# Latent attention with a gated output on eight cores: narrower value tiles, a rearranged first stage and an output projection partly drawn forward

**Profiler page.** How to read it: one execution, slowest core, us unless ns; L and a number is a source line. 1 busy time by engine, 2 the same in 40 slices (tenths; PEclk the granted TensorE clock), 3 DMA queues, 4 the chain that set the end, 5 groups by cost and what they waited for, 6 DMA issues and landing times.

```text
span 2472.2 us, 48919 instructions; the slowest of 8 cores (2462.9 to 2472.2 us)
## 1 busy us (share of the span) xinstructions
PE 2324.7 (94%) x17168; PEld 794.9 (32%) x17168; DVE 1005.1 (41%) x1680; ACT 2134.5 (86%) x2299; POOL 98.1 (4%) x164
## 2 busy tenths in 40 slices
PE   5988799999999999999999999999999999989996
PEld 5444333323333323232333233332333233322222
DVE  3578424434344434433343435343434444312223
ACT  2556499999999999898999999999999999999992
POOL 0000100000000000000000000000000000000000
PEclk9999899999999999999999999999999999999997
DMA  8567551222221312222231212221222122232333
GB/s 248 162 190 230 133 110 59 80 67 57 62 71 54 95 46 84 71 54 67 67 97 61 58 50 84 73 64 41 80 63 71 54 67 78 41 93 88 108 95 116
DMA packets 131370, 215.80 MB, mean 87 GB/s; under 512 B 23008, under 2 KB 88032, under 8 KB 129088
## 3 DMA queue, kind: packets, MB, share of 16 engines
q1 hardware_dynamic: 101856, 163.12, 22.1%
q0 software_dynamic: 29280, 49.56, 7.3%
HBM read 178.73 MB, written 41.42 MB: 89 GB/s over the span
## 4 chain that ended last, share of the span: by engine, by line
PE 64%; ACT 20%; issue 7%; DVE 5%; DMA 2%; ACTq 1%; SPq 0%; DVEq 0%; POOL 0%; POOLq 0%
ACT probs L1082 20%; PE ps L643 18%; PE ps L665 16%; PE ps L674 9%; PE ps L624 5%; PE ps L598 4%; PE ps L578 4%; PE ps L739 2%; DVE st_bn L780 2%; PE ps L683 1%; PE ps L715 1%; PE ps L552 1%; PE ps L616 1%; DMA k<-w_dkv_t 1%; PE ps L564 1%
## 5 line engine op out<-in xcount | busy, mean ns | idle before, releaser
L1082 ACT ACTIVATE probs<-ps 128x1024 bf16<-128x1024 f32 x2048 | 1977.0, 1025 | 144.9 <-PE ps L645 68.7
L643 PE MATMUL ps<-qt_d,arena 64*128 64x512 bf16 x1024 | 394.3, 385 | 33.7 <-ACT probs L1082 32.7
L643 PE MATMUL ps<-qt_d,k 64*128 64x512 bf16 x1024 | 395.3, 386 | 18.2 <-ACT probs L1082 16.9
L674 PE MATMUL ps<-probs,ones 128*32 128x512 bf16 x4096 | 410.0, 390 | 0.0
L645 PE MATMUL ps<-qt_d,k 64*128 64x512 bf16 x1024 | 396.5, 388 | 0.0
L645 PE MATMUL ps<-qt_d,arena 64*128 64x512 bf16 x1024 | 396.3, 387 | 0.0
L665 PE MATMUL ps<-probs,arena 128*64 128x512 bf16 x2048 | 319.1, 391 | 0.6 <-ACT probs L1082 0.6
L665 PE MATMUL ps<-probs,v 128*64 128x512 bf16 x2048 | 319.5, 392 | 0.0
L830 DVE TENSOR_TENSOR ab_buf<-ps,trig_r 128x512 bf16<-128x512 f32 x160 | 110.3, 690 | 392.1 <-PE ps L598 292.6
L674 PEld LDWEIGHTS ps<-probs,ones 128*32 128x32 bf16 x4096 | 105.1, 93 | 422.9 <-issue 422.9
L643 PEld LDWEIGHTS ps<-qt_d,arena 64*128 64x128 bf16 x1024 | 94.7, 92 | 308.8 <-issue 298.2
(11 more groups left out here) (96 smaller groups left out, 1673.2 us busy)
## 6 DMA issues: line engine op xcount, KB each, us to landing
ckv_in<-ckv_h SPq DMA_DIRECT2D x112, 512.0 KB, 3.8
arena<-xb SPq DMA_DIRECT2D x80, 512.0 KB, 8.2
trig_r<-trig SPq DMA_DIRECT2D x128, 256.0 KB, 3.0
ge_h<-arena POOLq DMA_DIRECT2D x64, 256.0 KB, 3.9
k<-ge_h SPq DMA_DIRECT2D x16, 1024.0 KB, 6.5
ckv_h<-ckv_in POOLq DMA_DIRECT2D x16, 512.0 KB, 7.8
out<-arena POOLq DMA_DIRECT2D x16, 512.0 KB, 7.1
xnt_h<-arena POOLq DMA_DIRECT2D x4, 1024.0 KB, 8.1
```

The source lines that it names most:

```text
L643: pe.matmul(bank(2 * s), k_res(g)[0:64, 128 * k:128 * (k + 1)], qt(g, 0, 64, c), start=True, stop=True)
L674: i = pe.matmul(bank(5)[q:q + 32, :], ones[:, :], prob(2 * j + t, h), start=(k == 0), stop=(k == NK - 2))
L1082: a.activation(probs[:, 1024 * (i % R):1024 * (i % R + 1)], score(i), AF.Exp, scale=0.125).then_inc(SEM[f"s_empty{s}"], 1)
```

**Starting point.**

| what | value |
|---|---|
| time, median of 3 | 2474.11 us |
| the profiled execution's own time | 2473.74 us |
| its span on the slowest core | 2472.2 us (cores from 2462.9) |
| TensorE matmul busy | 2324.7 us, 94% |
| ScalarE busy | 2134.5 us, 86% |
| VectorE busy | 1005.1 us, 41% |
| of this, the exponentials (2048) | 1977.0 us, mean 1025 ns |
| value products, 64 columns (4096) | 638.6 us |
| sums of the probabilities, 32 columns (4096) | 410.0 us |
| bias products in the first 200 us (128 matmuls) | 27.6 us |
| mean granted clock, slowest core | 0.989 |

**Task.**

```python
def reference(x, ...):                     # x: (2, 8192, 1024) float32
    xn = layernorm(x)
    # attention: 16 heads of 64, latent width 512
    h = layernorm(xn) * ln_scale + ln_bias
    c_q, c_kv = h @ w_down_q.T, h @ w_down_kv.T          # 1024 -> 512
    q = rope(heads(c_q @ w_up_q.T))
    k = rope(heads(c_kv @ w_up_k.T))
    v = heads(c_kv @ w_up_v.T)
    attn = softmax(q @ k.T / 8)
    s = (attn @ v) @ w_out.T + xn
    # gate: linear layer and eight low-rank adapters mixed by a router
    gating = softmax(xn @ router_w.T + router_b)
    lora = einsum((xn @ lora_A), lora_B, gating)
    g = silu(xn @ base_w.T + base_b + 2 * lora)
    return x + s * g
```

**Modification.** Five things are changed. The value products use tiles of 32 columns, the form of the sums behind them, and twice as many matmuls. The exponential drops its wait for the value products that read its buffer before. In the first stage the key weights are loaded ahead of x, the key bias product stands before the first transposes, the query bias product is made in bfloat16 from a copy that GpSimd makes, VectorE scales both weights, and the statistics are spread by one tile per step. The last query chunk's projection over its first seven head pairs is made in the last head pair's first chunk (`pp`), gated and added to the residual there; after the loop one matmul per output tile is left (`pf`). The last reciprocal is made on ScalarE as a logarithm and an exponential, and the last product reads the value bank directly.

```diff
@@ first stage @@
+    yield ("wload", 1)
     for t in range(12):
         yield ("xload", t)
         if t == 3:
-            yield ("wload", 1)
-        if t == 7:
             yield ("wload", 0)
             yield ("trig", 0)
+    yield ("wscale", 1)
+    yield ("beta", 1)
...
     yield ("agg", 1)
-    yield ("beta", 1)
-    yield ("wscale", 1)
+    yield ("wscale", 0)
...
-            if i == 1 and j == 1:
-                yield ("wscale", 0)
-                yield ("beta", 0)
-            if i < 15 and j >= 2:
-                yield ("bn", 4 * i + 2 * j)
-                yield ("bn", 4 * i + 2 * j + 1)
+            if i < 15:
+                yield ("bn", 4 * i + 4 + j)
...
+                    if kind == "cq" and i == 2 and j == 0:
+                        yield ("beta", 0)
@@ steps @@
         if i == 7 * 256:
             yield ("wout",)
-            yield ("atin", 0)
-            yield ("atin", 1)
-            yield ("gein", 0)
-            yield ("gein", 1)
+            for st in (("atin", 3), ("gein", 12), ("gein", 13), ("gein", 14),
+                       ("gein", 15), ("atin", 0), ("gein", 0), ("gein", 1)):
+                yield st
+            after(i + 18, ("pp_ready",))
...
-    for p in range(4):
-        yield ("rcp", e, p)
     yield ("aomul", e)
-    for part in _po_parts(NCH - 1):
-        yield from part
+    for q in range(8):
+        yield ("pf", q)
+
+
+def _pp_parts():
+    out = []
+    for tt in range(12, 16):
+        for h in range(2):
+            out += _parts(("pp", tt, h), f"b{h}", 7)
+    out[-1].append(("atin", 1))
+    return out
@@ TensorE, beta @@
                         i = pe.matmul(
                             psum(st)[:, m:m + 1],
-                            wstage(w)[:, 512 * k + 128 * m:
-                                      512 * k + 128 * (m + 1)],
-                            vecs[:, 8 + k:9 + k], start=(k == 0),
+                            (wstage(1) if w else wbeta)[:, o:o + 128],
+                            vecs[:, 8 + k:9 + k] if w else
+                            beta_bf[:, k:k + 1], start=(k == 0),
                             stop=(k == 7))
@@ TensorE, av @@
                 for t in range(2):
-                    for h in range(2):
+                    for q in range(4):
                         pe.matmul(
-                            bank(4)[64 * h:64 * (h + 1), :],
-                            v_res(g)[:, 128 * (k + t) + 64 * h:
-                                     128 * (k + t) + 64 * (h + 1)],
-                            prob(2 * j + t, h), start=(k + t == 0),
+                            bank(4)[32 * q:32 * (q + 1), :],
+                            v_res(g)[:, 128 * (k + t) + 32 * q:
+                                     128 * (k + t) + 32 * (q + 1)],
+                            prob(2 * j + t, q // 2), start=(k + t == 0),
                             stop=(k + t == NK - 1))
@@ TensorE, pf (new) @@
+                pe.matmul(po_bank(q), ao_sb[:, 128 * (tt - 12):
+                                            128 * (tt - 11)],
+                          wout[:, 7168 + 512 * h:7168 + 512 * (h + 1)],
+                          start=True, stop=True).then_inc(SEM["p_pe"], 1)
@@ VectorE, pf (new) @@
+                v.tensor_tensor(pf_t(q), po_bank(q),
+                                ge[:, 512 * h:512 * (h + 1)],
+                                ALU.mult).then_inc(SEM["v_po"], 1)
+                if q % 2 == 0 or q == 7:
+                    v.wait_ge(SEM["v_po"], q + 1)
...
+                    v.tensor_tensor(e, pf_t(q), e,
+                                    ALU.add).then_inc(SEM["v_out"], 1)
@@ ScalarE @@
             elif kind == "exp":
                 i = st[1]
                 s = i % 2
                 a.wait_ge(SEM[f"s_full{s}"], i // 2 + 1)
-                if i >= R:
-                    a.wait_ge(SEM["av"], (i - R) // 2 + 1)
                 a.activation(probs[:, 1024 * (i % R):1024 * (i % R + 1)],
                              score(i), AF.Exp,
                              scale=0.125).then_inc(SEM[f"s_empty{s}"], 1)
+            elif kind == "bc" and st[1] == NT // NK - 1:
+                a.wait_ge(*full(st))
+                link(a.activation(rec_sb[:, :], psum(st), AF.Ln))
+                a.wait_ge(SEM["a_c"], chain[0])
+                a.activation(rec_sb[:, :], rec_sb[:, :], AF.Exp,
+                             scale=-1.0).then_inc(SEM["a_pf"], 1)
@@ GpSimd @@
+        gp.wait_ge(SEM["wb0"], 16)
+        gp.tensor_copy(wbeta, wstage(0)).then_inc(SEM["g_cast"], 1)
...
+            elif kind == "pf" and st[1] in (1, 3, 5):
...
+                gp.tensor_tensor(e, pf_t(q), e,
+                                 ALU.add).then_inc(SEM["p_add"], 1)
```

More of the change, by code:

```diff
@@ L300, in _steps @@
         for st in later.pop(i, ()):
-            if st[0] == "po_ready":
+            if st[0] == "pp_ready":
+                queue += _pp_parts()
+            elif st[0] == "po_ready":
                 queue += _po_parts(st[1])
@@ L322, in _po_parts @@
             out += _parts(("po", tt, h), f"b{h}", 8)
-        if tt + 2 < 16:
+        if tt + 2 < 12:
             out[-1].append(("gein", tt + 2))
-    if n + 2 < NCH:
-        out[-1].append(("atin", n + 2))
+    if n == 0:
+        out[-1].append(("atin", 2))
     return out
@@ L383, in build_nc @@
     ones = T("ones", [128, 32], BF16)
+    beta_bf = T("beta_bf", [128, 8], BF16)
     probs = T("probs", [128, R * 1024], BF16)
@@ L457, in ge_in @@
     def ge_in(tt):
+        if tt >= 14:
+            return ar[:, 12288 + 2048 * (tt - 14):14336 + 2048 * (tt - 14)]
+        if tt >= 12:
+            return cq_keep[:, 4096 * (tt - 12):4096 * (tt - 11)].bitcast(F32)
         return k0[:, :].bitcast(F32)[:, 2048 * (tt % 2):
@@ L461, in at_buf, with po_bank, pf_t @@
     def at_buf(n):
-        return v0[:, 4096 * (n % 2):4096 * (n % 2 + 1)]
+        o = 4096 * ((n + 1) % 2)
+        return v0[:, o:o + 4096]
+    def po_bank(q):
+        return bank((0, 1, 2, 3, 6, 7, 5, 4)[q])
+    def pf_t(q):
+        return ar[:, 18432 + 512 * q:18944 + 512 * q]
     def k_res(g):
@@ L468, in v_res @@
         return v1 if g % 2 else v0[:, :]
+    wbeta = probs[:, 0:4096]
     def wstage(w):
@@ L481, in bank_bf @@
         return psb[:, 1024 * b:1024 * (b + 1)]
-    names = (["ph0", "ph1", "wb0", "wb1", "a_ws", "v_bn", "v_agg", "v_nm", "v_ws", "v_c",
+    names = (["ph0", "ph1", "wb0", "wb1", "g_cast", "v_beta", "a_pf", "pf", "p_add", "p_pe", "v_bn", "v_agg", "v_nm", "v_ws", "v_c",
               "v_own", "v_gmx", "v_es1", "v_po", "v_out", "v_gat", "v_ge", "v_ao",
@@ L488, in build_nc @@
              [f"full_{s}" for s in BANK] + [f"empty_{s}" for s in BANK] +
-             [f"xld{i}" for i in range(XR)] +
+             [f"xld{i}" for i in range(XR)] + ["outd2"] +
+             [f"gep{i}" for i in range(12, 16)] +
              [f"{n}{i}" for n in ("sb", "kin", "trg") for i in range(3)] +
@@ L548, in tensor_program @@
                     pe.wait_ge(SEM["ph0"], 64)
-                pe.wait_ge(SEM[f"wb{w}"], 16)
+                    pe.wait_ge(SEM["wb1"], 16)
+                else:
+                    pe.wait_ge(SEM["g_cast"], 1)
+                    pe.wait_ge(SEM["v_beta"], 1)
                 for m in range(4):
                     for k in range(8):
+                        o = 512 * k + 128 * m
                         i = pe.matmul(
                             psum(st)[:, m:m + 1],
-                            wstage(w)[:, 512 * k + 128 * m:
-                                      512 * k + 128 * (m + 1)],
-                            vecs[:, 8 + k:9 + k], start=(k == 0),
+                            (wstage(1) if w else wbeta)[:, o:o + 128],
+                            vecs[:, 8 + k:9 + k] if w else
+                            beta_bf[:, k:k + 1], start=(k == 0),
                             stop=(k == 7))
@@ L574, in tensor_program @@
                     pe.wait_ge(*emptied(("xt", 4 * cc + 3)))
-                    pe.wait_ge(SEM["v_ws"], 1)
-                    pe.wait_ge(SEM["a_ws"], 1)
+                if m == 0 and cc == 0:
+                    pe.wait_ge(SEM["v_ws"], 1 if kind == "ckv" else 2)
                 for k in range(8):
@@ L727, in tensor_program @@
                         stop=True))
-            elif kind == "po":
+            elif kind == "pf":
+                q = st[1]
+                tt, h = 12 + q // 2, q % 2
+                if q == 0:
+                    pe.wait_ge(SEM["v_ao"], 32)
+                    pe.wait_ge(SEM["s_empty0"], NT // 2)
+                    pe.wait_ge(SEM["s_empty1"], NT // 2)
+                if q == 4:
+                    pe.wait_ge(SEM["a_pf"], 1)
+                    pe.wait_ge(*emptied(("po", 11, 1)))
+                pe.matmul(po_bank(q), ao_sb[:, 128 * (tt - 12):
+                                            128 * (tt - 11)],
+                          wout[:, 7168 + 512 * h:7168 + 512 * (h + 1)],
+                          start=True, stop=True).then_inc(SEM["p_pe"], 1)
```

(125 more changed lines are left out.)

**Effect.** Change in run time: -5.0%.

| | before | changed |
|---|---|---|
| executions compared | 2472.78, 2474.11, 2474.84 us | 2348.96, 2350.12 us |
| ratio, 95% interval | | 0.9497 (0.9474 to 0.952) |
| span of the profiled execution | 2472.2 us | 2347.3 us |
| first stage: start to first exponential | 293.9 us | 272.7 us |
| loop: first exponential to the last copy of the sums | 2135.6 us | 2054.2 us |

Of the changed kernel's four executions the other two (2557.34 and 2583.89 us) were disturbed on one die and are left out, as is one of before. The kernel is 5.0% faster. The 124.9 us between the spans are 21.2 in the first stage, 81.4 in the loop and 22.4 in the end.

What follows compares the result with a forecast made beforehand. TensorE and ScalarE were taken to bound each other in the loop, with ScalarE the limit after the change. From 2474 us, 90 (loop), 15 (first stage) and 18 (end) come off: 2351 us, range 2312 to 2400.

Steps and rivals of the forecast that it cites:

- about 0.11 us of TensorE's time every two steps: Loop: each change of tile shape costs some 0.11 us; 1024 of them, about 110 us of TensorE's time, go away.
- 90 us off: Loop: ScalarE becomes the limit; with gate work and some stalls the loop takes 2070 us, a gain of 90.
- this floor: Loop, stretch without pieces: 8 exponentials took 7.93 us, 0.99 each, so ScalarE needs 2030 us for the exponentials.
- The projection drawn forward: Loop, stretch without pieces: the projection fills TensorE's free time there; no time of its own in the sum.
- The wait: Loop: the dropped wait was met long before in every step; only a few us, inside the loop's 90.
- First stage: Two 13.8 us float32 bias products block TensorE; one moves under x's loads, one shrinks to a few us: 15 us gained.
- End: After the last sums: 43.5 us fall to 25 us, a gain of 18.
- The prediction's own three terms: End: about 4.5 us of normalization, thirteen VectorE passes of 0.8 us, some 9 us for the last store; put as 25.
- The rival in which the four extra matmuls cost 0.053 us each for issue: Loop: matmuls don't run side by side; 218 us cost against 110 saved, ending at 2549 us; slower by over 2%: 0.03.

**Why the prediction was right in sum, and where its terms were not.**

**The cause.** The change makes the kernel 124 us faster (2474.1 to 2350 us), and most of that is the tile shape of the value products. With it alone the kernel before ran at a ratio of 0.9663, 83 us less, and 93 us less by the two of the three executions compared in which no core's granted clock was under 0.987; with the dropped wait alone at 0.9982, 4.5 us less. That it is the change of shape, not narrowness, was shown by a kernel without the wait that computes every second key tile's value products in 64 columns and the others in 32: it ran at 0.9977, with 0.12 us lost at the point between the 64-column and the 32-column products and none ahead of the sums. The prediction had read this from the trace of before (0.55 us from value products to sums, although four sums cleared in about 0.33) and had it right: about 0.11 us of TensorE's time every two steps. In the weight loads the traces show where this time lies: behind a group of the same shape the loads of the sums started 0.21 us ahead of their matmuls, behind another shape together with them, and a load lasts 0.09 us. The Trainium skill, "TensorEngine Tiling (Array Packing)", section Key Properties, says that changing the tiling mode, not merely the tile, drains TensorE. By that rule, the trace agrees: 0.44 us where the shape stays, 0.55 where it changes.

Where the gain falls fits this too. A chunk is one query chunk of 64 steps, with 32 such changes of shape, 3.5 us of TensorE's time. The 27 chunks from the second to the last of the seventh head pair took 66.2 us each before, 63.3 with the tiles alone and 63.1 with both edits.

**What the tiles were worth in the loop.** The prediction took 90 us off, with ScalarE as the new limit at 0.99 us an exponential, 2070 us for the loop. The step that failed is this floor. It was read from 8 exponentials inside a row of 62, which in the trace of before is this:

```profile
2164.41 59.65 ACT L1082 ACTIVATE probs<-ps 128x1024 bf16<-128x1024 f32 x62 [0.18 <-PE ps L645]
```

That is (59.65 - 1.02) / 61 = 0.961 us each. With tiles alone 64 in a row took 0.936 us each, with the wait dropped alone 54 took 0.945, and with both edits 55 took (50.69 - 1.02) / 54 = 0.920:

```profile
2074.64 50.69 ACT L1080 ACTIVATE probs<-ps 128x1024 bf16<-128x1024 f32 x55 [0.35 <-PE ps L645]
```

Nor was 0.961 the engine's own pace. In the trace of before most exponentials of that row start 0.91 or 0.92 us after the one ahead, and about every fourth 1.07 or 1.08 us. The late ones are those whose scores come late: with value products and sums between them, two score products started 1.20 us apart (2195.18 and 2196.38 us), longer than an exponential needs, and the exponential starts 0.16 us after its score products end. So TensorE's order held ScalarE there, though TensorE was busy only 83% of the stretch. Each edit shortens just these late distances. With tiles alone the score products are 1.08 us apart and the late distance is 0.96 us; with the wait dropped alone the exponential starts 0.10 us after its scores and the late distance is 1.03 us; with both edits it is 0.91 us, as the others are. The Trainium skill, "ScalarE: Activation LUTs", section What ACT_TABLE_LOAD costs, says that back-to-back activations overlap by about 93 ns; as an estimate from that page, 1025 - 93 = 932 ns an exponential. The trace agrees nearly: 0.91 to 0.92 us where nothing is late.

As a result tiles and wait together take 101.5 us off the loop, not 90: it took 2034.1 us, 36 under the predicted 2070. The prediction also let the loop begin at 265 us; the first exponential stands at 293.9, so the loop was 2135.6 us long (1.043 us a step) and not 2163 (1.056). With the right length its floor would have given 66 us. That the term came out as near as it did is luck: two errors of opposite sign, and then the loss described next.

**The projection drawn forward.** The prediction said that it fills TensorE's free time in the stretch without pieces, at no cost. That failed. The chunk where it stands takes 75.4 us, against 60.2 with tiles and wait alone. Its first matmul stands in TensorE's fixed order ahead of a transfer that hasn't landed: TensorE waited 7.6 us, ScalarE 8.6, and the granted clock was 0.61 in the 10 us around it. With its release ten steps later, and nothing else changed, the chunk took 65.5 us, and the kernel 2335.57 us for 2348.96 (profiled executions; some of that stands in the loop's first chunk). That is 9.9 us of stall and 5.3 us of work that isn't free. The end fell by 22.4 us, of which this projection is a part; how large a part was not run by itself.

**The wait.** The prediction gave it a few us. Alone it brought 4.5 us (3.6 in the loop). The size is right. That the wait was always long met is not all of it, as an exponential that stands ready for its scores starts 0.16 us after them with this wait and 0.10 without.

**First stage.** The prediction had 15 us, from the bias products; measured are 21.2, and the reason was right only in part. The first key bias product did move under the loads, but the transposes behind it start no earlier (39.7 us for 38.7), as they now wait 9.3 us for the rows that ScalarE normalizes, which it begins at 38.3 us and began at 33.2 before. The first down projection starts 5.8 us earlier. The other 15.4 us come later in the stage, where the prediction looked for nothing. The waits of TensorE in the first stage before the change (us in total, times, longest):

```profile
PE ps L598 <- DVE k L851: 15.1, 9, 1.7
PE ps L624 <- DVE qt_d L851: 9.1, 4, 3.1
```

and after it:

```profile
PE ps L652 <- DVE qt_d L901: 8.0, 4, 2.0
...
PE ps L626 <- DVE k L901: 2.6, 3, 1.4
```

TensorE's wait for VectorE's key writes went from 15.1 us to 2.6. The windows of before from 150 to 250 us:

```profile
150.00:200.00 50.00, 42.62 (x325) 24.61 (x326) 38.61 (x81) 28.08 (x38) 3.01 (x4) 0.97 0.76 228
200.00:250.00 50.00, 43.15 (x341) 24.86 (x340) 40.67 (x84) 30.65 (x41) 3.01 (x4) 1.00 0.75 232
```

and of the changed kernel:

```profile
150.00:200.00 50.00, 49.51 (x384) 28.31 (x382) 44.77 (x93) 35.47 (x45) 3.34 (x5) 1.00 0.83 269
200.00:250.00 50.00, 49.15 (x400) 29.22 (x399) 42.45 (x87) 35.39 (x46) 3.76 (x5) 1.00 0.60 208
```

In these rows stand the stretch and its length, then the busy us and instructions of PE, PEld, DVE, ACT and POOL, the granted clock, the DMA share and GB/s. TensorE went from 43 busy us in 50 to 49. VectorE's statistics had come in runs of two tiles (four instructions of 0.68 us each; eight such runs stand in the chain that ended last before, 2.39 us each), and now come one tile at a time. That this spreading is the cause is argued from the traces; it wasn't run alone.

**End.** The prediction had 43.5 us fall to 25, a gain of 18; the same stretch fell to 20.6, a gain of about 23. The normalization took 4.3 us for 4.5, the passes on VectorE ran from 2331.1 to 2342.8 us, 11.7 for 10.4. The prediction's own three terms (4.5, 10.4 and 9) make 23.9 us, which it put as 25. The mis-sized term is the last store: 4.5 us for the 9 assumed from that of before, which is twice as large (512 KB for 256) and issued from GpSimd, where the changed kernel's is issued from SyncE. Which of the two made the difference was not run.

**Sum.** Predicted were 90 + 15 + 18 = 123 us off; the traces show 81.4 + 21.2 + 22.4, together 124.9 between the spans. Two terms were too small by 6 and 4 us and the loop's too large by 9, so the sum is better than its parts. The rival in which the four extra matmuls cost 0.053 us each for issue did not come true: twice the products were busy 634.3 us for 638.6.

**What to carry to other kernels.**

Where TensorE switches between tile shapes in a tight loop, read the start-to-start time of neighbouring groups against their streaming time; if two neighbours can share a shape, even with twice the matmuls, the gap at their border goes (here 0.11 us, 1024 times). The borders that are left can be priced the same way: in the changed kernel the score products start 0.32 us after the four sums, where four value products of the sums' shape take 0.22; nothing was tried against these. An engine's mean pace in a stretch where the other is not fully busy is not yet its floor: take the single distances from start to start over a whole row of its instructions, and see what the long ones wait for. Work drawn forward into idle time must be released behind its data, since in a fixed order its first wait is everybody's wait.

**What the runs showed of the hardware that was not expected.**

- Eight 32-column matmuls with 32-column loads took no more time than four 64-column ones: 0.44 us to the next group of the same shape (0.22 for four), for 0.55 to the next group of another shape.
- Behind a group of the same tile shape the weight loads of four 32-column matmuls start 0.21 us ahead of them, behind another shape together with them: the median over the 1024 groups of sums is 0.21 us in the changed kernel and 0.00 in the kernel before.
- Exponentials of 128x1024 that last 1025 ns each can follow each other every 0.91 to 0.92 us, with one semaphore wait each or with two. The second wait, though met long before, shows where an exponential starts as soon as its scores are there: 0.16 us after the end of the score products, and 0.10 without it.
- A wait of 7.6 us on TensorE cost 9.9 us: behind it score products took 0.60 us for 0.39, and the granted clock was 0.61 in the 10 us around the wait and 0.85 in the 8 us after them, that is partly at the lower level of 1.2 GHz.
